# An attention and gated-MLP kernel whose prologue is put in another order, with the rows of maxima placed by ScalarE's queue

**Profile.** The page is one execution under the profiler, slowest core; times in us unless marked ns, Lnnn a source line. Parts: engine busy times, 40 slices in busy tenths (PEclk is TensorE's granted clock), DMA queues, the critical chain, the costliest instruction groups (busy, mean ns, idle before and its releaser), DMA issues. The chain is left out here.

```text
span 804.2 us, 13930 instructions
## 1 busy us (share of the span) xinstructions
PE 699.6 (87%) x5328; PEld 515.1 (64%) x5328; DVE 560.9 (70%) x817; ACT 407.0 (51%) x574; POOL 308.1 (38%) x314
## 2 busy tenths in 40 slices
PE   4577487799998999997987996979999999999984
PEld 3455254365665656664654455768888988889884
DVE  5577345466776767678664463379899898998985
ACT  3632056467574766767565652444545354453522
POOL 5136357448574694842132421020404214041230
PEclk9796589799999999999899999799999999999996
DMA  4003916637367373736510501211021020210101
GB/s 139 1 4 123 147 24 163 104 98 173 105 175 139 96 199 104 201 86 172 129 53 5 213 24 66 65 53 27 7 73 52 26 78 0 78 35 19 52 1 53
DMA packets 48592, 67.62 MB, mean 84 GB/s; under 512 B 6232, under 2 KB 27224, under 8 KB 48536
## 3 DMA queue, kind: packets, MB, share of 16 engines
q1 hardware_dynamic: 48436, 66.74, 31.7%
q10 hardware_dynamic: 100, 0.13, 0.1%
HBM read 43.12 MB, written 23.07 MB: 82 GB/s over the span
## 5 line engine op out<-in xcount | busy, mean ns | idle before, releaser
L684 DVE TENSOR_REDUCE bmax<-mx_ps 128x8 f32<-128x1024 f32 (+1 forms) x150 | 183.5, 1223 | 127.0 <-PE mx_ps L918 126.5
L585 ACT ACTIVATE prob<-ex_ps 128x1024 f32<-128x1024 f32 x160 | 163.7, 1023 | 95.8 <-PE ex_ps L946 93.4
L450 POOL TENSOR_SCALAR_AFFINE_SELECT prob<-prob 128x512 f32<-128x512 f32 x128 | 81.7, 652 | 164.0 <-ACT prob L585 163.6
L1167 POOL TENSOR_TENSOR hm_l<-v_sb,hm_h 128x2048 fp32r<-128x2048 f32 x8 | 38.0, 4746 | 211.8 <-ACT hm_h L1221 211.8
L1444 PE MATMUL u_ps<-x1h,w_up_parts 128*128 128x512 f32 x256 | 91.3, 397 | 4.1 <-DVE v_sb L1293 4.1
L1444 PE MATMUL g_ps<-x1h,w_gate_parts 128*128 128x512 f32 x256 | 91.8, 399 | 1.4 <-DVE x1l L1284 1.4
L963 PE MATMUL pv_ps<-prob,v_sb 128*32 128x512 f32 (+3 forms) x1024 | 88.1, 465 | 0.0
L1207 ACT ACTIVATE qk_raw<-g_ps 128x512 f32<-128x512 f32 x64 | 37.8, 592 | 92.2 <-PE g_ps L1444 92.0
L903 PE MATMUL mx_ps<-mask_b,half_id 64*128 64x128 bf16 (+1 forms) x600 | 47.9, 240 | 26.2 <-DVE bmax L684 23.9
L903 PEld LDWEIGHTS mx_ps<-mask_b,half_id 64*128 64x128 bf16 x600 | 17.4, 95 | 78.4 <-DVE bmax L684 59.6
L1488 PE MATMUL d_ps<-wd_h,hm_h 128*128 128x256 f32 x224 | 63.3, 283 | 0.9 <-DVE hm_l L1361 0.4
(11 more groups left out here) (172 smaller groups left out, 1601.2 us busy)
## 6 DMA issues: line engine op xcount, KB each, us to landing
y_sb<-x SPq DMA_DIRECT2D x12, 512.0 KB, 4.3
xT_sb<-xT SPq DMA_DIRECT2D x8, 512.0 KB, 3.7
q_st<-q_parts SPq DMA_DIRECT2D x32, 128.0 KB, 4.0
k_st<-k_parts SPq DMA_DIRECT2D x32, 128.0 KB, 4.4
x<-y_sb SPq DMA_DIRECT2D x8, 512.0 KB, 3.1
...
```

The lines of the kernel that those rows point to most:

```text
L450: nc.gpsimd.affine_select(out=block, in_=block, compare_op=ALU.is_ge, fill=0.0, base=0, pattern=[[0, n], [1, P]], channel_multiplier=-1).t ...
L585: nc.scalar.activation(out, ex_ps[:], ACT.Exp).then_inc(ex_act, 1)
L684: nc.vector.tensor_reduce(out=out, in_=src, axis=AX.X, op=ALU.max).then_inc(mx_read, 1)
L1167: nc.gpsimd.tensor_tensor(hm_l[par][:, 0:4, :], h[0][:], hm_h[par][:, 0:4, :].bitcast(f32), ALU.subtract).then_inc(hm_ls[0], 1)
```

**Old kernel.**

- time, median of three executions: 812.5 us (811.11 to 817.47)
- profiled execution: 805.91 us, span 804.2 us
- mean granted clock of TensorE: 0.937
- busy: TensorE, VectorE, ScalarE, GpSimd: 87%, 70%, 51%, 38% of the span
- slot 0 of batch 0 (first score step): 102.16 us
- slot 0 of batch 1, of batch 2: 157.44 us, 204.98 us

**Reference program.**

```python
q, k, v = (x @ W.T for W in (Wq, Wk, Wv))     # split into 16 heads of 16
q, k = _apply_rope(q), _apply_rope(k)
scores = jnp.where(causal, q @ k.T / 4, -jnp.inf)
x = _layernorm(x + (jax.nn.softmax(scores) @ v) @ Wo.T)
h = _sparsify_2to4(jax.nn.silu(x @ w_gate) * (x @ w_up))
x = _layernorm(x + h @ w_down)
```

**Modification.** It makes six edits, all in the attention phase.

1. `PROLOGUE` is another list. Replicas and fills of batch 0 alternate where they stood in blocks of 8, 5, 4 and 5; batch 1's projections, `V` of batch 0 and batch 1's transposes stand singly between them, and all four projections of batch 2 and the first five fills of batch 1 are part of it. The loop begins at slot 0. Batch 2 now follows the common distances of `MISC` (its transposes in slots 3, 5, 9 and 9 of batch 0, where they were in 6, 7, 8 and 8), and its rope is on GpSimd ahead of the loop.
2. Batch 1's first five fills alternate between the two pairs of banks; slot 0's scores wait until `ex_ps` has been read (`mx_read`).
3. Replicas' high parts lie in `aT_h` and `aT_l`, no longer in `part_h`; the high parts of batch 1's transposes leave by ScalarE's queue (`spill_first_high`).
4. Rows of maxima are placed by ScalarE's queue, two DMAs of two rows, the high part in slot −4 and the low one in slot −3; the transpose of maxima is in slot −5, it was in −4. `place_ones` now stands just ahead of batch 0's `ev_nm`.
5. `split_low(1)` on GpSimd waits until batch 0's rope is done; one fourfold copy is made ahead of QK 3's eviction.
6. 40 warm-up matmuls of 256 columns run on TensorE ahead of the first projection.

```diff
-    ("QK", 1, -48), ("QK", 2, -46), ("QK", 3, -45), ("nm", 0, -4), ("aT", 0, 37), ("aT", 1, 37), ("Wo", 0, 39),
+    ("QK", 1, -48), ("QK", 2, -46), ("QK", 3, -45), ("nm", 0, -5), ("aT", 0, 37), ("aT", 1, 37), ("Wo", 0, 39),
-QUARTER_2 = [-31, -31, -25, -20]
-AT_2 = {("QK", 2): -43, ("QK", 3): -41, ("T", 0): -34, ("T", 1): -33, ("T", 2): -32, ("T", 3): -32}
+FIRST_FILLS = 5
+    ("F", 0, 0), ("R", 0, 4), ("QK", 1, 1), ("F", 0, 1), ("R", 0, 5), ("F", 0, 2), ("R", 0, 6), ("F", 0, 3), ("R", 0, 7),
...
+    ("F", 0, 15), ("QK", 2, 1), ("F", 0, 16), ("F", 0, 17), ("F", 0, 18), ("F", 0, 19), ("QK", 2, 2),
+    ("nm", 0, 0), *[("F", 1, f) for f in range(FIRST_FILLS)], ("QK", 2, 3),
+PLACE_AT = [-4, -3]
-G_FROM, G_TO = -5, SLOTS * (B - 1) + 51
+G_FROM, G_TO = 0, SLOTS * (B - 1) + 51
...
-        PER_SPILL, PER_STACK, PER_NM = 4 * 16, 8 * 16, 4 * 16
+        PER_SPILL, PER_STACK, PER_NM = 4 * 16, 8 * 16, 2 * 16
+        def replica_h(i):
+            return (aT_h, aT_l)[i // 2 % 2][:, i % 2, :]
-            return ex_ps if b == 0 and f % 2 else mx_ps
+            return ex_ps if FILLS * b + f < FILLS + FIRST_FILLS and f % 2 else mx_ps
...
             split_high(1)
+            pool.wait_ge(rope, 3 * NT)
             split_low(1)
             for n in range(3 * NT):
                 rope_op(pool, nc.gpsimd, 1, n)
+            split_high(2)
+            split_low(2)
             wait_made(pool, "R", 0, 15)
             nc.gpsimd.memset(v_sb[1][:], 1.0).then_inc(v_ones, 1)
-            split_high(2)
-            split_low(2)
+            for n in range(3 * NT):
+                rope_op(pool, nc.gpsimd, 2, n)
...
+            def place_maxima(b, e):
+
+                if e == 0:
+                    act.wait_ge(nm_h, b + 1)
+                else:
+                    wait_evacuated(act, "nm", b, 0)
+                if b >= 2:
+                    act.wait_ge(ex_done, STEPS * (b - 1))
+                act.dma_start(q_st[b % 2][ROWS_MAX + e:P:ROWS].bitcast(f32),
+                              (nmaxT_h, nmaxT_l)[e][:].bitcast(f32)).then_inc(nm_dma, 16)
+
+            def spill_first_high(i):
+                n = T_PART[i]
+                act.wait_ge(qkT_h, i + 1)
+                dst = (q_parts, k_parts)[n // 2][1, 8 * (n % 2):8 * (n % 2) + 8]
+                e_h = (1, 0)[n // 2]
+                act.dma_start(dst[:, DH * e_h:DH * e_h + DH], part_h[:, i, :].bitcast(f32)).then_inc(spill[i // 2], 16)
...
                 elif op == "nm":
+                    place_ones()
                     ev_nm(b)
-                    place_first_maxima()
-                if (op, i) == ("R", 15):
-                    place_ones()
-                if (op, b, i) == ("QK", 0, 3):
-                    for t in range(NT):
+                    for e in range(2):
+                        place_maxima(b, e)
+                if op == "QK" and b == 0 and i >= 2:
+                    for t in {2: (0,), 3: (1, 2, 3)}[i]:
                         repeat_heads(t)
...
+                if b == 0 and n == 0:
+                    pe.wait_ge(mx_read, FILLS + FIRST_FILLS - 1)
...
+            for _ in range(WARM_UP):
+                nc.tensor.matmul(mx_ps[:, 0, 0:2 * P], mask_b[:, 0, :], mask_b[:].rearrange("p n k -> p (n k)"),
+                                 start=True, stop=True)
```

More of the change, by code:

```diff
@@ L56 @@
 QUARTER_AT = [-32, -30, -25, -20]
[L57 to L69 removed]
+FIRST_FILLS = 5
+PROLOGUE = [
[8 rows of a table added]
+    ("nm", 0, 0), *[("F", 1, f) for f in range(FIRST_FILLS)], ("QK", 2, 3),
+]
+PLACE_AT = [-4, -3]
 LN_AT = [47, 48]
[L71 to L72 removed]
+G_FROM, G_TO = 0, SLOTS * (B - 1) + 51
+WARM_FROM, WARM, WARM_END, WARM_UP = SLOTS * (B - 1), 2, 24, 40
 def slot_of(op, b, i):
@@ L78, in slot_of @@
         return None
-    at = next(at for o, n, at in MISC if (o, n) == (op, i))
-    if b == 2:
-        at = AT_2.get((op, i), at)
-    return SLOTS * b + at
+    return SLOTS * b + next(at for o, n, at in MISC if (o, n) == (op, i))
 def batch_at(g, at):
@@ L364, in fill_stack @@
                             sp.dma_start(dst[lo:lo + n, hh].bitcast(f32), src[at:at + n, hh]).then_inc(stack[b % 2][j], 16)
-            def place_maxima(b):
-                wait_evacuated(sp, "nm", b, 0)
-                if b >= 2:
-                    sp.wait_ge(ex_done, STEPS * (b - 1))
-                for hp in range(2):
-                    for e in range(2):
-                        at, maxima = ROWS * hp + ROWS_MAX + e, (nmaxT_h, nmaxT_l)[e]
-                        sp.dma_start(q_st[b % 2][at:at + 1].bitcast(f32),
-                                     maxima[HH * hp:HH * hp + HH].bitcast(f32)).then_inc(nm_dma, 16)
             def load_x(b):
@@ L398, in _ @@
             for g in range(G_FROM, G_TO):
-                if (b := batch_at(g, -2)) is not None and b > 0:
-                    place_maxima(b)
                 for i in range(4):
@@ L527, in high_qkT @@
                 wait_made(act, "T", b, i)
-                if b == 1:
-                    wait_evacuated(act, "R", 0, 12 + i)
-                elif i % 2 == 0:
+                if b > 1 and i % 2 == 0:
                     act.wait_ge(spill[i // 2], PER_SPILL * (b - 1))
@@ L555, in place_ones @@
                                   ones[:, None, :].broadcast_to([2, HH, S])).then_inc(ones_in, 16)
-            def place_first_maxima():
-                wait_evacuated(act, "nm", 0, 0)
-                for hp in range(2):
-                    for e in range(2):
-                        at, maxima = ROWS * hp + ROWS_MAX + e, (nmaxT_h, nmaxT_l)[e]
-                        act.dma_start(q_st[0][at:at + 1].bitcast(f32),
-                                      maxima[HH * hp:HH * hp + HH].bitcast(f32)).then_inc(nm_dma, 16)
+            def place_maxima(b, e):
[13 more added lines that the diff above has]
+                act.dma_start(dst[:, DH * e_h:DH * e_h + DH], part_h[:, i, :].bitcast(f32)).then_inc(spill[i // 2], 16)
             def ev_nm(b):
@@ L633, in _ @@
                         ev_oT(b, j)
+                for e in range(2):
+                    if (b := batch_at(g, PLACE_AT[e])) is not None and b > 0:
+                        place_maxima(b, e)
                 for u in range(2):
@@ L664, in stack_replica @@
                 hh, a = divmod(i, 2)
-                nc.vector.scalar_tensor_tensor((q_st, k_st)[a][0][:, hh, :], part_h[:, i % 4, :].bitcast(f32),
+                nc.vector.scalar_tensor_tensor((q_st, k_st)[a][0][:, hh, :], replica_h(i).bitcast(f32),
                                                low_row[:, a:a + 1], bank_of("R", 0, i)[:], ALU.mult,
@@ L893, in max_masks @@
                 kind = FILL_KIND[f % 5][1]
-                before = FILLS * b + f - (1 if b == 0 else 0)
+                before = FILLS * b + f - (1 if FILLS * b + f < FILLS + FIRST_FILLS else 0)
                 if before > 0:
```

22 lines of the change are left out of this document (6 added, 16 removed), and 6 rows, old and new, of the table PROLOGUE.

**Estimate beforehand.** TensorE was taken as nearly full in the batches, with one chain before the first exp step. Terms (a) to (c) −19.2, (d) −6.3, (e) +2 sum to −23.5 us from the median 812.5: 789.0 us, range 781 to 797.

**After the run.** New time over old: 0.962, so faster.

The changed kernel takes 785.19 us (median of four executions, 781.24 to 793.41), the kernel before on the same chip 814.7: a ratio of 0.962, with a 95% interval of 0.956 to 0.969.

The account below looks back on a forecast made before the run.

Parts of the forecast that it names:

- (a): To the first replica: it starts at 24.3 instead of 27.59, −3.3 us; the warm-up matmuls buy nothing.
- (b): From first replica to `nmax`: 8 us of VectorE's waits left of 11.1, `nmax` at 70.0 (61.9 to 73.0).
- (c): From `nmax` to slot 0: stack wait goes, ones waited for; 13 us, slot 0 at 83.0; (a) to (c) −19.2 us.
- (d): Batch 0: no wait for batch 2's first stack at slots 15 and 16; −6.3 us (−9 to −2).
- (e): Rows of maxima by ScalarE: 4.4 us of waits can go, issues cost 6.4; +2 us (−5 to +10).
- rows land no earlier: Rows held up by the next stacks' loads, not SyncE's queue; the 4.4 us stay: 793.4 us, chance 0.12.
- the prologue did not stay loose: Rival, prologue: half clock throughout, all 11.1 us of waits kept, slot 0 at 88.0: 800 us, chance 0.14.
- no stack was late: Rival: stacks are late all the same; 8 us of it would give 797 us, chance 0.05.
- ScalarE's issues did not slow the batches: Slower case: 14 issues hold ScalarE, fully on the path; at 2.6 us each 823 us, chance 0.04.

Follow-up runs that it names:

- e6: e4 without GpSimd's wait for batch 0's rope ahead of the low split of batch 1: 770.6 us, ratio 0.956.
- e5: e4 without the 40 warm-up matmuls: 771.2 us, ratio 0.950.
- e11: The changed kernel with rows of maxima by SyncE, transpose of maxima in slot −4, third quarter's loads three slots later, behind the rows: 774.3 us, ratio 0.959.
- e4: The changed kernel, SyncE issuing the third quarter of the next stack only when this batch's rows of maxima have landed: 765.4 us, ratio 0.946.
- e7: e4 with batch 1's first five fills on one pair of PSUM banks: 770.7 us, ratio 0.954.
- e9: The changed kernel with ones issued behind QK 1 of batch 2 and third quarter's loads waiting for the landed rows: 763.6 us, ratio 0.948.
- e10: The kernel before with the third quarter's loads three slots later, behind the rows of maxima on SyncE's queue: 796.5 us, ratio 0.989.

**Why the prediction was right, step by step.**

**(a)** First replica at 24.3 forecast, 23.5 measured: the size is near, the reason half right. That the new wait frees VectorE of the low split is shown by e6 (1.6 us there, 2.2 forecast). That the first rope operation must wait for GpSimd's high split until 14.3 was wrong: it ran at 12.94 for 0.69 us, in the midst of the 3.19 us of that split. The trace of the kernel before had a sign of it, in the row ahead of the 2.87 us one in the earlier trace rows:

```profile
14.15 0.69 DVE L304 TENSOR_TENSOR qk_rot<-qk_raw,cos_sb 128x512 f32<-128x512 f32 x1 [2.03 <-ACT qk_raw L513]
```

It waited for ScalarE's eviction and began 0.13 us ahead of the split's end. So the warm-up does buy something, 2.4 us of the first replica in e5; the prediction gave it nothing in the sum, with 1 us as a bound. That −3.3 us came near the measured −4.1 is in part luck. And the sum took the term in full at slot 0, which the runs do not bear out: with the first replica 1.6 us later `nmax` was 0.6 us later in e6 and no later in e11. The Trainium skill (SBUF — State Buffer, "SBUF: two separate sides") lets a VectorE operation with two SBUF inputs and a GpSimd operation that reads SBUF exclude each other. The runs here agree for the two-operand split (2.88 us); beside the one-operand split they do not (0.69 us for operations that begin in its midst), except once, at its very start, in e4:

```profile
10.99 2.79 POOL L436 TENSOR_SCALAR xh<-xT_sb 128x1024 fp32r<-128x1024 f32 x1 [5.15 <-DMA xT_sb<-xT]
```

```profile
11.04 1.53 DVE L658 TENSOR_TENSOR wo_l<-prob,wo_h 128x512 fp32r<-128x512 f32 x1
```

The same operation takes 0.68 or 0.69 us in the other kernels, where it begins ahead of the split. The measurement decides.

**(b)** `nmax` at 70.0 forecast, 69.75 measured. Both parts of the reasoning hold: VectorE's waits between the two add up to 7.5 us (8 forecast), the longest 2.46 for a replica's high part and 2.07 for a fill, and TensorE's granted clock of 0.91 in that stretch is the half clock for some 8 of 46 us. No run puts the old order of replicas and fills back, nor edit 3; that the order did this is argued from these rows.

**(c)** 13 us from `nmax` to slot 0, 13.8 measured. Each piece was seen: no wait for the stack (0.62 us), VectorE idle for the ones ahead of `low_nm`, then five maxima in a row (e7: without the second pair 4.6 us more). The ones' landing was put at 3 us, with 5 as the upper bound, and took 75.33 − 71.27 = 4.06 us from the end of the second issue; in e5 it took 8.5, so the bound was too low, and it was luck that this execution had the shortest of the landings seen. e9 beside e4 shows what the new place of `place_ones` costs: 3.6 us of the first exp step between these two executions.

**(d)** −6.3 us forecast for batch 0, −9.3 measured. Slots 15 and 16 took 5.05 us, 5.1 forecast. So the main part came as forecast: 12.89 − 5.05 = 7.8 us. The term was too small because it put 1.5 us against this for a half clock in the first three slots, and these took 8.8 us in both kernels; another 0.8 us went ahead of slot 15, where the transposes moved, and 0.6 behind slot 16.

**(e)** +2 us forecast, +5.1 measured from batch 1 to the last step, and both of its figures were wrong. The waits were to shrink by 4.4 us; they grew by 4.3. The issues were to cost 6.4 us; e4 has them all in batches of 45.5 us, and e11 without them is no shorter there. The rival "rows land no earlier" named the cause and had 0.12. By the Trainium skill (DMA: Bandwidth & Descriptors, "Issuing engines are not separate DMA queues") another issuing engine saves only time on the sequencer; e11 beside e4 agrees for batches 0 to 4, and e10 shows that what is issued ahead of the rows counts. The step that failed is the reading of the earlier trace rows: the rows were taken to wait on SyncE's queue, and the loads issued just ahead of them were not followed to their landing.

That the sum came out within 1.2 us of the measured span is luck: 3.0 us of gain too little in (d) and 1.9 us behind the last step, priced at nothing, stand against 3.1 us of loss too little in (e) and 0.6 us too much gain up to slot 0. The other rivals: the prologue did not stay loose, no stack was late, and ScalarE's issues did not slow the batches (e4).
